# Dense feed-forward and ternary preparation in one stage, and convolution taps read from PSUM, in a four-layer tower

### Which function is being tuned?

```python
ffn = jax.nn.relu(x_norm2 @ W1 + b1) @ W2 + b2        # 256 -> 1024 -> 256
x = x + ffn
...
def act_quant(x):
    scale = 127.0 / jnp.clip(jnp.max(jnp.abs(x), axis=-1, keepdims=True), 1e-05)
    return jnp.clip(jnp.round(x * scale), -128, 127) / scale
def weight_quant(w):
    scale = 1.0 / jnp.clip(jnp.mean(jnp.abs(w)), 1e-05)
    return jnp.clip(jnp.round(w * scale), -1, 1) / scale
...
h = bit_linear(x, w1)                                 # x = layernorm(h); 256 -> 1024
h = depthwise_conv1d(h, conv_w, conv_b)               # 3 taps along the sequence, per channel
h = jax.nn.silu(h)
return bit_linear(h, w2)                              # 1024 -> 256, added to h
```

### What was edited?

**One stage for three.** `experts`, the weight stage and the input stage are replaced by `dense_and_bits`. The dense weights are loaded by SP at the start of the attention stage ahead of it (`load_dense`), into a part of `region_a`. The unit order becomes group by group, both halves of a group in a row. `y_ps` is one buffer of four tiles instead of two. Summing, rounding and transposing of the ternary weights stand between the first units; statistics, rounding and transposing of the input follow as each group of `k.h` is done, four tiles at a time (`quantize`). The scaling with rounding constant is ScalarE's (`scale_up`). The rounded input is multiplied by its factor (`step`) before it is transposed, and kept as two fp32r parts, `x_high` and `x_low` (what the first leaves over).

**The layers stage** (`bit_layers`). Each channel tile takes four fp32r matmuls (two parts, two halves of the features) instead of two bf16 ones. `pad`, `padded` and `unit_bc` are gone: the middle tap and the outer taps read the product in PSUM, over 127 positions of each sequence for the outer ones. Four PSUM banks and four `taps` take turns (`DEEP`). POOL's multiplication is cut into four pieces, the scaling of each with the rounding constant is ScalarE's, and the last rounding of each VectorE's. `top_ps` and `scale_ps` share a bank. The output is added in two halves.

Some small tables move into `region_a` (`emb_rows`, `score_rows`, `value_rows`).

```diff
+def load_dense(k, sp):
+    w1, w2 = dense_weights(k)
...
+    for n in range(2):
+        sp.dma_start(w1[:, n], from_w1[:, n]).then_inc(k.load_dense.sem, 16)
+        sp.dma_start(w2[:, n], from_w2[:, n]).then_inc(k.load_dense.sem, 16)
+def dense_and_bits(nc, k, bits, hidden_bias):
...
+                pe.wait_ge(k.load_dense.sem, k.load_dense.all())
+                for u in range(UNITS + 1):
+                    if u < UNITS:
+                        first(u)
+                    if u == 1:
+                        weight_means()
+                    if u == 3:
+                        turn_weights(2)
+                        turn_weights(3)
+                    if u >= 4 and u % 2 == 0:
+                        turn_input(CHUNK * (u - 4) // 2 + 2)
+                        turn_input(CHUNK * (u - 4) // 2 + 3)
+                    if u:
+                        second(u - 1)
+                    if u == 2:
+                        turn_weights(0)
+                        turn_weights(1)
+                    if u >= 3 and u % 2:
+                        turn_input(CHUNK * (u - 3) // 2)
+                        turn_input(CHUNK * (u - 3) // 2 + 1)
+                for t in range(TILES - CHUNK, TILES):
+                    turn_input(t)
...
+                def quantize(c):
+                    to = x[:, c % 2]
+                    dve.wait_ge(sig("combined").sem, sig("combined").nth(2 * c + 1))
+                    for j in range(CHUNK):
+                        nc.vector.bn_stats(stats[:, j], k.h[:, CHUNK * c + j]).then_inc(sig("stats").sem, 1)
...
+                    for j in range(CHUNK):
+                        last = nc.vector.tensor_scalar(to[:, j], k.h[:, CHUNK * c + j], mom[:, j, 0:1], rstd[:, j:j + 1],
+                                                       ALU.subtract, ALU.mult)
+                    link(last)
+                    link(nc.vector.tensor_reduce(top[:], to, AX_X, ALU.max, apply_absolute_value=True))
...
+                    dve.wait_ge(sig("scaled").sem, sig("scaled").nth(c))
+                    link(nc.vector.tensor_scalar(to, to, ROUND, 127.0, ALU.subtract, ALU.min))
+                    for j in range(CHUNK):
+                        last = nc.vector.tensor_scalar(to[:, j], to[:, j], -128.0, step[:, j:j + 1], ALU.max, ALU.mult)
+                    last.then_inc(sig("rounded").sem, 1)
...
+def bit_layers(nc, k, bits):
...
+                        if u >= DEEP:
+                            pe.wait_ge(sig("taps").sem, sig("taps").nth(u - DEEP))
+                        for t in range(KT):
+                            for rows in (bits.x_high, bits.x_low):
+                                last = nc.tensor.matmul(h_ps[u % DEEP][:].rearrange("p b s -> p (b s)"),
+                                                        bits.w1T[:, t, P * m:P * (m + 1)],
+                                                        rows[:, t, c * WIDE:(c + 1) * WIDE],
...
+                run([(0, hidden(0)), (0, hidden(1)), (1, turn_highest), (0, hidden(2)), (1, spread_scale), (0, hidden(3)),
+                     (0, hidden(4)), (0, hidden(5)), (0, hidden(6)), (0, hidden(7)), (1, output)])
...
+                run([(0, middle_tap(0)), (0, middle_tap(1)), (0, silu(0)), (0, middle_tap(2)), (0, silu(1)),
+                     (1, keep_scale), (0, middle_tap(3)), (0, silu(2)), (0, middle_tap(4)), (1, scale_up(0)),
+                     (0, silu(3)), (0, middle_tap(5)), (1, scale_up(1)), (0, silu(4)), (0, middle_tap(6)),
+                     (1, scale_up(2)), (0, silu(5)), (1, scale_up(3)), (0, middle_tap(7)), (0, silu(6)), (0, silu(7))])
...
+                    for i in range(PIECES):
+                        part = piece(act_h[c % 2], i)
+                        nc.gpsimd.tensor_tensor(part, part, spread(scale_bc[:, c % 2].unsqueeze(1), [P, CT // PIECES, WIDE]),
+                                                ALU.mult).then_inc(sig("scaled").sem, 1)
...
+                        nc.vector.scalar_tensor_tensor(to[:, :, 1:S], source[:, :, 0:S - 1], k.conv_w[:, m, 0:1],
+                                                       to[:, :, 1:S], ALU.mult, ALU.add).then_inc(sig("first_tap").sem, 1)
```

618 lines of the change are left out of this document (307 added, 311 removed).

### What does the profiler show before the change?

One profiled execution on the slowest core, in us unless ns is written; L12 is line 12 of the kernel. 1 busy time (PEld: TensorE's weight loads), 2 busy tenths in 40 slices (PEclk: granted clock), 3 DMA queues, 4 the chain that ended last, 5 costly groups with the idle time before them and its releaser, 6 DMA issues. The chain is left out here.

```text
span 2000.2 us, 25102 instructions
## 1 busy us (share of the span) xinstructions
PE 1283.7 (64%) x8940; PEld 897.8 (45%) x8943; DVE 1013.2 (51%) x2342; ACT 436.3 (22%) x920; POOL 474.6 (24%) x715
## 2 busy tenths in 40 slices
PE   4888995089922999499442332582206638886998
PEld 4556774067721677356310111341205526664443
DVE  1685766012226787401588775336206634443786
ACT  0232332011111444222133222221105610000100
POOL 0002210600045443200011112341751145431000
PEclk9898998589975999799755566555659967777899
DMA  3700000244222000200000000000216633310001
GB/s 112 292 0 2 2 2 2 66 136 142 95 69 31 2 2 2 60 26 1 18 0 0 0 0 0 0 0 1 80 40 194 208 111 49 46 33 0 0 0 42
DMA packets 71295, 93.45 MB, mean 47 GB/s; under 512 B 33785, under 2 KB 52896, under 8 KB 69401
## 3 DMA queue, kind: packets, MB, share of 16 engines
q1 hardware_dynamic: 59417, 66.93, 10.2%
q0 software_dynamic: 11776, 25.14, 5.5%
HBM read 58.52 MB, written 41.94 MB: 50 GB/s over the span
## 5 line engine op out<-in xcount | busy, mean ns | idle before, releaser
L1125 POOL DMA_INDIRECT xT<-moe_rows_out,moe_back x96 | 98.3, 1024 | 220.0 <-DMA moe_rows_out<-experts_y 177.4
L2728 PE MATMUL mixture_pair_ps<-region_a,mixture_xT 128*128 128x512 f32 x256 | 122.7, 607 | 0.0
L1116 POOL DMA_INDIRECT moe_rows_in<-rows,moe_to x96 | 93.8, 977 | 85.2 <-POOLq L1031 39.1
L2550 PE MATMUL hyena_a_ps<-hyena_w_taps,hyena_padded 128*128 128x256 f32 x192 | 80.3, 602 | 0.0
L1246 DVE COPY experts_xT<-experts_turn_ps 128x256 f32<-128x256 f32 x40 | 15.7, 421 | 118.1 <-PE experts_turn_ps L1197 118.1
L2690 DVE SCALAR_TENSOR_TENSOR h<-mixture_pair_ps,mixture_share,h 128x256 f32 (+1 forms) x128 | 61.9, 484 | 25.4 <-PE mixture_pair_ps L2728 23.0
L1763 POOL TENSOR_TENSOR bit_layers_hidden<-bit_layers_hidden,bit_layers_scale_bc 128x4096 f32<-128x4096 f32 x4 | 35.2, 8806 | 160.3 <-ACT bit_layers_scale_bc L1749 160.3
L1210 PE MATMUL experts_hidden_ps<-experts_xT,experts_w 128*128 128x320 f32 x256 | 72.4, 442 | 0.6 <-DVE experts_xT L1246 0.6
L1723 PE MATMUL bit_layers_y_ps<-bitlinear_w2T,bit_layers_q 128*128 128x256 bf16 x128 | 23.5, 370 | 76.4 <-DVE bit_layers_q L1816 76.4
L1350 DVE TENSOR_TENSOR h<-experts_y_ps,h 128x256 f32<-128x256 f32 x32 | 11.3, 416 | 119.2 <-PE experts_y_ps L1320 119.2
L2302 PE MATMUL swiglu_x_ps<-const_sb,swiglu_x 128*128 128x128 f32 x128 | 20.7, 290 | 79.1 <-DMA swiglu_x<-moe_rows_in 79.1
(11 more groups left out here) (483 smaller groups left out, 3339.3 us busy)
## 6 DMA issues: line engine op xcount, KB each, us to landing
moe_rows_in<-xT SPq DMA_DIRECT2D x13, 1024.0 KB, 13.9
experts_w<-in_L_ffn_w SPq DMA_DIRECT2D x16, 512.0 KB, 5.5
swiglu_x<-moe_rows_in SPq DMA_DIRECT2D x32, 256.0 KB, 3.2
moe_rows_out<-swiglu_y POOLq DMA_DIRECT2D x32, 256.0 KB, 2.6
swiglu_raw<-in_L_ffn_W SPq DMA_DIRECT2D x96, 64.0 KB, 2.2
experts_x<-moe_rows_in SPq DMA_DIRECT2D x8, 640.0 KB, 6.6
moe_rows_out<-experts_y SPq DMA_DIRECT2D x8, 640.0 KB, 3.7
region_b<-in_L_ffn_w SPq DMA_DIRECT2D x2, 1024.0 KB
```

What stands on the lines that cost most here:

```text
L1116: nc.gpsimd.indirect_dma_start(moe.rows_in, bass.IndirectOffsetOnAxis(moe.to[:, j, t:t + 1], axis=0), k.rows[:, t, :], None, bounds_check= ...
L1125: nc.gpsimd.indirect_dma_start(to[:, j], None, moe.rows_out, bass.IndirectOffsetOnAxis(moe.back[:, j, t:t + 1], axis=0), bounds_check=moe. ...
L2550: nc.tensor.matmul(a_ps[n][:, 0:D], padded[:, n, f, j:j + S], w_taps[:, j, f], start=False, stop=(j == 2 and f == KT - 1))
L2728: last = nc.tensor.matmul(pair_ps[q][:], xT[:, n, f], expert_w[:, 2 * q:2 * q + 2, f, :], start=(f == 0), stop=(f == KT - 1))
```

### How long did it take before?

| | us |
|---|---|
| median of 3 runs | 2002.53 (2001.06 to 2003.82) |
| the profiled execution, its own time | 2002.0 |
| its span in the trace | 2000.2 |
| PE busy in the span | 1283.7 |
| DVE busy | 1013.2 |
| ACT busy | 436.3 |
| POOL busy | 474.6 |

### What happened to the run time?

New time over old: 0.950, so faster.

The changed kernel takes 1902.4 us in the median (1900.6 to 1904.7, four runs), against 2003.0 for the kernel before in the same measurement: a ratio of 0.950, interval 0.948 to 0.952. That is 100.6 us off; 1903 was forecast. Its profiled execution took 1900.6 us, with a span of 1898.8.

What follows compares the result with a forecast made beforehand. Four rewritten stages, run in sequence between barriers, put 398.4 us at stake. Dense end at 974.4 plus 163 for layers gives 1137.4 against 1236.5, 99.1 off: 1903, range 1891 to 1912 (0.68), 8 in 10 within 1883 to 1921.

Steps and rivals of the forecast that it cites:

- Start of the dense stage: Dense weights loaded an attention stage earlier, so TensorE begins at about 838.4, not 851.65: 13.2 us off.
- TensorE's 121.3 us: TensorE's dense stage work: products 113.1, bf16 transposes 3.4, means 0.6, input transposes 3.7, handovers 0.5; ends at 959.7.
- The chain of a group: Dense stage, four tiles from last product to `rounded`: 11.3 us within TensorE's 14.1, no stall, 2.8 us to spare.
- Tail: Dense stage's uncovered last group: 11.3 us, then 3.0 for four tiles, 0.4 for the barrier; stage end 974.4.
- A round of the layers stage: Layers stage, search to search: 39.6 / 38.0 / 33.4 us with TensorE lower, mixed, higher, against 50.8.
- mixed: Layers stage with TensorE between its lower and higher clock levels, the middle case taken: rounds of 38.0 us, stage 163.
- Opening and closing: Layers stage at lower, mixed, higher clock: eight tiles to first search 19 / 18 / 17 us, closing 32.5 / 31 / 28.5.
- TensorE at the higher level throughout: Rival: TensorE at its higher clock level through the whole layers stage, 146 us, total 1886; chance 0.12.
- at the lower level throughout: Rival: TensorE at its lower clock level through the layers stage, 170 us, total 1910; inside the forecast's range, no separate chance.
- Taps held by POOL: Rival, layers stage: outer taps still take turns with POOL's pieces, 5 us that do not fit, 15 in all: 1918; chance 0.07.
- The dense loop: Rival: a dearer `quantize` step stalls TensorE in the dense stage; 8 us of excess give 16: 1919; chance 0.10.
- four times that: Rival, layers stage: fp32r matmuls cost four passes, 1.71 us each at the lower level: 2021, slower; chance 0.02.

Runs made afterwards that it cites:

- load_late: Changed kernel with the dense weights' loads back at the start of the dense stage, ahead of the ternary weights': 1912.5 us.
- slack_8: Changed kernel with the dense stage's search for a row's highest value in `quantize` done nine times instead of once: 1947.3 us, dense stage 176.9.
- warm_16: Changed kernel with matmuls that nothing reads (16, 6 and 16) filling TensorE's waits in the layers stage: 1897.8 us, layers stage 159.7.
- sbuf_taps: Changed kernel with outer taps reading a fixed SBUF tile instead of the product in PSUM: layers stage 176.4 us, 10.7 more.
- before_psum_taps: Kernel before with only the outer taps reading the product in PSUM, over four banks: layers stage 175.7 us against 200.3.
- deep_2: Changed kernel with two PSUM banks and two taps in turn in the layers stage instead of four: 1904.0 us, layers stage 169.3.
- one_piece: Changed kernel with POOL's multiplication, ScalarE's scaling and the last rounding in one piece instead of four: 1908.5 us, layers stage 172.9.
- high_only: Changed kernel multiplying only the first part of the scaled input, two fp32r matmuls a tile instead of four: 1896.7 us, layers stage 159.3.
- units_first: Changed kernel with the search ahead of the sums and the units ahead of the first three pairs of outer taps: 1872.1 us, layers stage 131.4.

### Why the prediction came out, step by step

**Start of the dense stage.** 13.2 us off were forecast, 13.5 came (TensorE's idle time 15.27 and 1.74). The time itself, 836.38 for 838.4, is early by what the stages ahead happened to take. That it was the early load alone was not right: load_late shows 8.7 for it and leaves 4.8 to the queue's order.

**TensorE's 121.3 us** were 119.0 (836.38 to 955.4). By the starts in the trace of after, the products took 112.9 (113.1 forecast), the 32 bf16 transposes 1.8 (3.4), the means 0.1 (0.6), the 24 transposes of the input 2.9 (3.7) and one wait for `bits_x_low` at 947.77 1.3 (0.5 for handovers). The bf16 term took its price from the weight stage, where the granted clock was 0.66; in the new place it was 1.00.

**The chain of a group** was 12.0 instead of 11.3 us, most of the excess at POOL's two steps, 1.41 us with their handovers for my 0.9, and the slack 1.75 instead of 2.8. No wait on `rounded` or `hidden` followed inside the loop, as forecast; slack_8 shows that it would have followed soon, and at more than its own length.

**Tail.** 14.3 and 0.4 forecast, 16.2 measured: 12.0 for the chain, 3.65 for four tiles through transpose, copy and subtraction (3.0 forecast), the rest the barrier. The two misses of the dense part nearly cancel, 135.3 for 136.0, which is luck. Why 184.7 us became 135.3 is read from the two traces: apart from load_late no run undoes a part of it.

**A round of the layers stage**, by my terms, in the second round: search 7.04 (7.05); to outer tap 2, 3.7 (3.1); a pair 1.4 (1.44); `units` 2.0 (1.99); spreading and copy 2.8 (2.55); POOL's start to the output's first matmul 13.2 (12.2); output 5.0 (5.9); next tile to the search 3.5 (3.7). Sum 38.6 for 38.0, in which a shortfall of 1.1 in the output and the next tile offsets part of an excess of 1.8 elsewhere. The links ahead of the output ran at TensorE's lower level, the output and the next tile partly at the higher one: mixed, as chosen, though made of two kinds of links and not of an average. The term that was mis-sized most is POOL's, and the miss lies behind POOL. Up to the end of its pieces 10.4 us were forecast (8.8, 0.4 and 1.2 for roundings in between) and 9.84 came. From there to the output's first matmul 1.8 were forecast and 3.3 came (1056.12 to 1059.45): the rounding that POOL had held for 2.60 us put VectorE behind, so that a pair of taps and two roundings, not one, still stood there. The third round is the same (a rounding of 2.89, then 3.3); in the first none took more than 1.41, 2.0 us came behind POOL, and the whole term was 12.3.

**Opening and closing** were 18.8 and 32.0 for 18 and 31. The closing had been worked out from the old one with POOL's 8.8 us left in it, and the four pieces took 10.13.

**The rivals.** TensorE at the higher level throughout did not occur (granted clock 0.63 to 0.69 in the rounds), and warm_16 could not force it. Nor did it run at the lower level throughout: 0.50 would have been granted then, and 170 us forecast for 165.7. Taps held by POOL: not one, and sbuf_taps shows what it would have cost, 10.7 us for my 15. The dense loop didn't stall. My price for that rival left out the last group, which nothing covers: 8 us of excess would have cost 16 in the loop and 8 more in the tail, and by slack_8 the lower level on top. A matmul took 0.43 or 0.23 us, never four times that.

The forecast for the rewritten stages was 1.6 us too optimistic (97.5 for 99.1): the layers stage came 2.7 longer than forecast, the dense part 0.7 shorter. That the median lies only 0.6 us from 1903 is luck by comparison, since other stages alone moved by 3.9 us between the two traces. The row that carried most was the held tap: before_psum_taps shows 24.6 of the layers stage's 34.6 us for it. What is left of the 34.6 is a balance of several (the multiplication into `padded`, roundings under the taps, banks, against matmuls that cost 6.4), of which deep_2, one_piece and high_only price three in the changed kernel; they overlap and don't add up, and the multiplication's own share was not measured.

### What carries over to other kernels?

When an engine's instruction lasts ten times its twin beside another engine's long one, find out which memory its inputs lie in: reading one input from PSUM took an eighth off a stage. After such a change read the chain anew, because the engine that was full no longer is: here the order of VectorE's queue, with ScalarE's fitted to it, was now worth 34 us of 166, and the clock 6. And see how much slack hides a step that costs nothing: 1.75 us in 14 is not much, and a stall costs its length and then the clock.

### What was not expected of the hardware?

- A rounding of 1,024 columns from SBUF to SBUF takes 0.69 us alone and 1.41, 2.08 or up to 2.89 beside POOL's pieces, as forecast. Not expected was that POOL loses too: its four pieces take 9.84 to 10.35 us in the rounds and 10.13 in the closing, against 8.80 to 8.97 in one piece, and single ones last 2.34 to 2.87.
- Scaling 4,096 columns on ScalarE takes 3.71 us at once and 4 x 1.15 in four.
- Filling TensorE's gaps with 38 matmuls of 512 columns a round raised the mean granted clock from 0.69 to 0.82 and the round's time fell by 1.0 us only; the reordering of units_first raised it to 0.81 without added work.
